# Pairwise bilinear products: fields transposed in pairs, x loaded thirteen tiles ahead, bias as rows, eight packed units of W

**Trace summary.** The page is one execution under the profiler, slowest core; times in us unless marked ns, Lnnn a source line. Parts: engine busy times, 40 slices in busy tenths (PEclk is TensorE's granted clock), DMA queues, the critical chain, the costliest instruction groups (busy, mean ns, idle before and its releaser), DMA issues.

```text
span 244.4 us, 3945 instructions
## 1 busy us (share of the span) xinstructions
PE 211.1 (86%) x1317; PEld 171.4 (70%) x1342; DVE 164.6 (67%) x328; ACT 145.4 (60%) x239; POOL 183.6 (75%) x164
## 2 busy tenths in 40 slices
PE   7898999999999999999699998989898989993000
PEld 2576888888888888878578786868687878762000
DVE  5885877878787878777557777767676867685000
ACT  4698876666667676766537675757567574621000
POOL 7012999999999999998939898897979797565000
PEclk9999999999999999999979999999999999999555
DMA  6998899999999999999999999999999999999940
GB/s 230 348 331 268 322 378 372 405 426 408 409 425 428 429 422 446 405 423 425 426 423 433 431 419 441 406 444 405 438 416 441 410 440 410 440 407 427 425 204 21
DMA packets 15048, 95.34 MB, mean 390 GB/s; under 512 B 2101, under 2 KB 3125, under 8 KB 11445
## 3 DMA queue, kind: packets, MB, share of 16 engines
q1 hardware_dynamic: 14757, 94.79, 94.5%
q10 hardware_dynamic: 272, 0.31, 0.4%
HBM read 9.82 MB, written 85.20 MB: 389 GB/s over the span
## 4 chain that ended last, share of the span: by engine, by line
PE 43%; DMA 32%; POOL 6%; issue 3%; DVE 3%; ACT 3%; POOLq 1%; SPq 1%; DVEq 0%
DMA out_dram<-out_sb 29%; PE slot L534 19%; PE slot L526 15%; PE turned L518 7%; POOL out_sb L282 6%; ACT t_sb L354 2%; DVE out_sb L443 2%; DMA b_sb<-in_L_rec_b_dram 2%; PE slot L564 2%; DMA bias_rows<-b_parts 1%; POOLq L127 1%; SPq L221 1%; DVE W_stack L428 1%; ACT W_stack L326 0%; ACT W_stack L317 0%
## 5 line engine op out<-in xcount | busy, mean ns | idle before, releaser
L443 DVE TENSOR_TENSOR out_sb<-slot,x_sb 128x544 f32<-128x544 f32 (+18 forms) x306 | 151.3, 553 | 56.0 <-PE slot L534 41.6
L534 PE MATMUL slot<-W_stack,x_stack 128*128 128x512 f32 (+15 forms) x560 | 141.7, 364 | 0.0
L282 POOL TENSOR_TENSOR out_sb<-t_sb,x_sb 128x768 f32<-128x768 f32 (+3 forms) x94 | 119.3, 1290 | 27.1 <-ACT t_sb L354 26.4
L526 PE MATMUL slot<-bias_rows,ones 128*128 128x512 bf16 (+1 forms) x311 | 105.0, 385 | 9.1 <-DVE out_sb L443 7.9
L534 PEld LDWEIGHTS slot<-W_stack,x_stack 128*128 128x128 f32 x560 | 98.2, 193 | 12.2
L518 PE MATMUL turned<-ident_r,x_parts 128*128 128x128 f32 x400 | 101.5, 324 | 0.7 <-DVE x_parts L423 0.7
L346 ACT ACTIVATE x_stack<-turned 128x512 fp32r<-128x512 f32 (+1 forms) x112 | 60.7, 551 | 44.6 <-PE turned L518 44.4
L518 PEld LDWEIGHTS turned<-ident_r,x_parts 128*128 128x128 f32 x400 | 76.0, 196 | 2.4 <-issue 1.1
L272 POOL TENSOR_TENSOR x_parts<-x_sb,x_parts 128x448 fp32r<-128x448 f32 (+2 forms) x60 | 62.0, 1048 | 12.1 <-ACT x_parts L338 11.9
L354 ACT ACTIVATE t_sb<-slot 128x1024 f32<-128x1024 f32 x47 | 48.3, 1027 | 25.0 <-PE slot L534 23.3
L526 PEld LDWEIGHTS slot<-bias_rows,ones 128*128 128x128 bf16 x336 | 31.2, 97 | 30.0 <-DVE out_sb L443 10.4
(11 more groups left out here) (19 smaller groups left out, 10.7 us busy)
## 6 DMA issues: line engine op xcount, KB each, us to landing
out_dram<-out_sb SPq DMA_DIRECT2D x12, 2816.0 KB, 17.5
out_dram<-out_sb SPq DMA_DIRECT2D x13, 1504.0 KB, 17.9
out_dram<-out_sb SPq DMA_DIRECT2D x13, 880.0 KB, 19.7
x_sb<-in_r_x_dram SPq DMA_DIRECT2D x16, 416.0 KB, 6.2
out_dram<-out_sb SPq DMA_DIRECT2D x3, 1280.0 KB, 9.0
out_dram<-out_sb SPq DMA_DIRECT2D x3, 720.0 KB, 7.4
out_dram<-out_sb SPq DMA_DIRECT2D x3, 576.0 KB, 10.3
out_dram<-out_sb SPq DMA_DIRECT2D x2, 784.0 KB, 8.9
```

What stands on the lines that cost most here:

```text
L282: last = nc.gpsimd.tensor_tensor(out_sb[t % 2][:, a:a + w], t_sb[n % 2][:, at:at + w], x_sb[t % RING][:, i + 1:F, :].rearrange("p f d -> p ...
L443: last = nc.vector.tensor_tensor(out_sb[t % 2][:, a:a + w], slot[use_of(t, u) % SLOTS][:, at:at + w], x_sb[t % RING][:, i + 1:F, :].rearra ...
L526: nc.tensor.matmul(slot[use_of(t, u) % SLOTS][:, lo:hi], ones[:, n // 3, :], bias_rows[:, at:at + hi - lo], start=True, stop=False)
L534: done = nc.tensor.matmul(slot[use_of(t, u) % SLOTS][:, a:z], x_stack[:, place[i] * P:(place[i] + 1) * P], W_stack[:, unit_at[u] + a:unit_ ...
```

**Timings so far.**

| | before |
|---|---|
| time, median of 3 | 245.43 us (245.39 to 246.28) |
| the profiled execution's own time | 246.18 us |
| its span | 244.4 us |
| TensorE matmul busy | 211.1 us (86%) |
| VectorE busy | 164.6 us (67%) |
| ScalarE busy | 145.4 us (60%) |
| GpSimd busy | 183.6 us (75%) |
| ScalarE, high parts of x (L338) | 32.4 us, 64 instructions |
| TensorE, transposes of x (L518) | 101.5 us, 400 instructions |
| DMA moved | 95.34 MB, mean 390 GB/s |
| HBM read, written | 9.82 MB, 85.20 MB |

**Task.**

```python
def _L0_rec_ref(x, W, b):            # x: 2048 x 26 x 32, W: 325 x 32 x 32, b: 325 x 32
    _I, _J = np.triu_indices(26, k=1)
    v_i = x[:, _I, :]
    v_j = x[:, _J, :]
    t = jnp.einsum('bpd,ped->bpe', v_i, W) + b[None, :, :]
    return t * v_j                   # 2048 x 325 x 32
```

**Modification.** Eight units of W, not six, are packed; GpSimd, not ScalarE and VectorE, makes their high and low parts, in the place of units 8 and 9 of `W_stack`. Two neighbouring fields of x are transposed by one matmul, and ScalarE copies each half of the transposes twice, to both halves of the partitions of `x_stack`. `x_parts` holds each part once. The x ring has 13 tiles, and all 13 are asked for ahead of the first store. Tile 0 is stored in 9 pieces and tile 1 in 5 (before: 17, 9, 9 and 5 for tiles 0 to 3). The bias arrives as 21 rows of 512 columns at partitions 0, 64 and 96, and VectorE makes its three parts in place. The order of the work in tile 0 and in the loops of GpSimd, ScalarE and TensorE is adapted. The core of the diff:

```diff
-SPREAD = (4, 5, 6, 7, 8, 9)
-GROUP = 3 * BANK
-GROUPS = -(-COLS // GROUP)
-B_COLS = 96
-B_ROWS = GROUPS * GROUP // B_COLS
+SPREAD = (1, 3, 4, 5, 6, 7, 8, 9)
+ORDER = (0, 2, *SPREAD, 10)
+GROUPS = -(-COLS // BANK)
+B_AT = (0, 64, 96)
...
-    SLOTS, T_BANKS, RING = 3, 2, 9
-    AHEAD, AFTER = 4, {7: (4, 5), 12: (6,), 16: (7, 8)}
+    SLOTS, T_BANKS, RING = 3, 2, 13
...
+    TURNS = [(8, 10, 6, 12), (4, 14, 2, 16), (0, 18, 20, 22), (24,)]
+    HALVES = [(0, 0), (0, 1), (1, 1), (1, 0), (2, 1), (2, 0), (3, 0)]
+    NT, NH = len(TURNS), len(HALVES)
...
+    PIECES = [(6, 14), (0, 6), (14, F - 1)]
...
     STORES = [(5, 4, 15), (9, 0, 4), (10, 15, F - 1)]
-    THIRD = [(2, 7, 12), (5, 4, 7), (5, 12, 15), (9, 0, 4), (10, 15, F - 1)]
-    SECOND = [(2, 7, 12), (4, 5, 7), (4, 12, 14), (5, 4, 5), (5, 14, 15), (7, 2, 4), (9, 0, 2), (9, 15, 17), (10, 17, F - 1)]
-    FIRST = [(0, 8, 9), (0, 10, 11), (1, 7, 8), (1, 11, 12), (2, 9, 10), (3, 6, 7), (3, 12, 13), (5, 4, 5), (5, 14, 15),
-             (4, 5, 6), (4, 13, 14), (7, 2, 4), (7, 15, 17), (9, 0, 1), (10, 18, F - 1), (8, 1, 2), (8, 17, 18)]
+    SECOND = [(2, 7, 12), (5, 4, 7), (5, 12, 15), (9, 0, 4), (10, 15, F - 1)]
+    FIRST = [(2, 7, 12), (4, 5, 7), (4, 12, 14), (5, 4, 5), (5, 14, 15), (7, 2, 4), (9, 0, 2), (9, 15, 17), (10, 17, F - 1)]
     CHUNKS = [(4, 15), (0, 4), (15, F - 1)]
...
-        x_parts = [sb(f"x_parts{h}", [P, F - 1, PARTS, D], fp32r) for h in range(2)]
+        x_parts = [sb(f"x_parts{h}", [P, F - 1, 2, D], fp32r) for h in range(2)]
...
+        bias_rows = sb("bias_rows", [P, BANK], bf16)
...
+            at = unit_at[SPREAD[-1] - (PACKS - 1 - j) % 2] + part * BANK
+            return W_stack[:, at:at + BANK]
...
             load_pack(sp, 0)
+            load_pack(sp, 1)
             load_w(sp, 2)
-            load_w(sp, 3)
-            load_w(sp, 4)
-            sp.wait_ge(bias_zero, 1)
-            for part, done in enumerate((1, 3, 4)):
-                sp.wait_ge(b_split, done)
-                sp.dma_start(bias_rows[part:part + 3 * GROUPS - 2:3, :], b_parts[:, part, :]).then_inc(bias_in, 16)
-            load_pack(sp, 1)
             load_x(sp, 1)
             load_pack(sp, 2)
-            load_w(sp, 5)
-            for t in range(2, AHEAD):
+            load_pack(sp, 3)
+            load_w(sp, 3)
+            for t in range(2, RING):
                 load_x(sp, t)
             for t in range(TILES):
-                for n, (u, lo, hi) in enumerate(stores_of(t)):
-                    if t == 0:
-                        for k in AFTER.get(n, ()):
-                            load_x(sp, k)
+                for u, lo, hi in stores_of(t):
...
+            def pack_high(j):
+                if j >= 2:
+                    pool.wait_ge(parts_out, 2 * (j - 1))
+                pool.wait_ge(pack_in[j], 16)
+                nc.gpsimd.tensor_copy(pack(HIGH, j), raw(j)).then_inc(pack_high_done, 1)
+            def pack_low(j):
+                pool.wait_ge(pack_high_done, j + 1)
+                nc.gpsimd.tensor_tensor(pack(LOW, j), raw(j), pack(HIGH, j).bitcast(fp32), ALU.subtract
+                                        ).then_inc(pack_low_done, 1)
...
+            for j in range(PACKS):
+                pack_high(j)
+                pack_low(j)
...
-            def x_empty(t, c):
+            def stack(t, h):
                 if t >= TILES:
                     return
-                n = len(TURNS[c]) * P
-                at = place[TURNS[c][0]] * P
+                c, odd = HALVES[h]
+                n = len(TURNS[c])
+                at = place[TURNS[c][0]]
+                half = P // 2
+                src = turned[(t * NT + c) % T_BANKS][odd * half:(odd + 1) * half, 0:n * P]
                 act.wait_ge(x_turned, t * NT + c + 1)
-                nc.scalar.activation(x_stack[:, at:at + n], turned[(t * NT + c) % T_BANKS][:, 0:n],
-                                     ACT.Copy).then_inc(x_stacked, 1)
+                for k in range(2):
+                    done = nc.scalar.activation(
+                        x_stack[k * half:(k + 1) * half, :].rearrange("p (f r) -> p f r", r=P)[:, at + odd:min(at + 2 * n, F - 1):2, :],
+                        src.rearrange("p (f r) -> p f r", r=P), ACT.Copy)
+                done.then_inc(x_stacked, 1)
...
+            dve.wait_ge(b_in, 16)
+            nc.vector.tensor_copy(bias_rows[:, :], b_sb).then_inc(b_split, 1)
+            for n, at in enumerate(B_AT[1:]):
+                low = slice(at, P)
+                dve.wait_ge(b_split, 2 * n + 1)
+                nc.vector.tensor_tensor(b_sb[low, :], b_sb[low, :], bias_rows[low, :], ALU.subtract).then_inc(b_split, 1)
+                dve.wait_ge(b_split, 2 * n + 2)
+                nc.vector.tensor_copy(bias_rows[low, :], b_sb[low, :]).then_inc(b_split, 1)
...
-                at = TURNS[c].index(i) * P
-                done = nc.tensor.matmul(turned[j % T_BANKS][:, at:at + P], x_parts[t % 2][:, i, :, :].rearrange("p r d -> p (r d)"),
-                                        ident_r[:, :], start=True, stop=True)
+                done = nc.tensor.matmul(turned[j % T_BANKS][0:n, at:at + P], x_parts[t % 2][:, i:i + n // (2 * D), :, :]
+                                        .rearrange("p f r d -> p (f r d)"), ident_r[:, :], start=True, stop=True)
...
+    groups = _np.pad(bias[order].reshape(COLS), (0, GROUPS * BANK - COLS)).reshape(GROUPS, BANK)
+    rows = _np.zeros((P, BANK), dtype=bias.dtype)
+    for at in B_AT:
+        rows[at:at + GROUPS] = groups
...
-        'L0_rec_b': _np.ascontiguousarray(_np.pad(bias[order].reshape(COLS), (0, GROUPS * GROUP - COLS)).reshape(B_ROWS, B_COLS)),
+        'L0_rec_b': rows,
```

More of the change, by code:

```diff
@@ L33, in unit_pairs @@
 def unit_pairs():
-    return [first_col(i) // D + k for fields, _ in UNITS for i in fields for k in range(F - 1 - i)]
+    return [first_col(i) // D + k for u in ORDER for i in UNITS[u][0] for k in range(F - 1 - i)]
 def lay_out(w):
     at = [0]
-    for fields, _ in UNITS:
-        at.append(at[-1] + sum(width(i) for i in fields))
-    lo, hi = at[SPREAD[0]], at[SPREAD[-1] + 1]
+    for u in ORDER:
+        at.append(at[-1] + sum(width(i) for i in UNITS[u][0]))
+    lo, hi = at[ORDER.index(SPREAD[0])], at[ORDER.index(SPREAD[-1]) + 1]
     pieces = w[:, lo:hi].reshape(D, (hi - lo) // (4 * BANK), 4, BANK)
@@ L56, in pairwise_bilinear_kernel @@
     NU = len(UNITS)
-    SLOTS, T_BANKS, RING = 3, 2, 9
-    AHEAD, AFTER = 4, {7: (4, 5), 12: (6,), 16: (7, 8)}
+    SLOTS, T_BANKS, RING = 3, 2, 13
     unit_cols = [sum(width(i) for i in fields) for fields, _ in UNITS]
-    unit_at = [sum(unit_cols[:u]) for u in range(NU)]
+    unit_at = [sum(unit_cols[v] for v in ORDER[:ORDER.index(u)]) for u in range(NU)]
     assert all(n <= 2 * BANK for n in unit_cols)
@@ L67, in pairwise_bilinear_kernel @@
     FIRST_GPS = (4, 8)
[L69 to L78, removed]
+    USES = [("unit", 0), ("parts", 1), ("parts", 3), ("unit", 1), ("unit", 2), ("parts", 4), ("unit", 3), ("parts", 5), ("unit", 4),
+            ("parts", 6), ("unit", 5), ("parts", 7), ("unit", 6), ("parts", 8), ("unit", 7), ("parts", 9), ("unit", 8), ("unit", 9), ("unit", 10)]
+    TURNS = [(8, 10, 6, 12), (4, 14, 2, 16), (0, 18, 20, 22), (24,)]
+    HALVES = [(0, 0), (0, 1), (1, 1), (1, 0), (2, 1), (2, 0), (3, 0)]
+    NT, NH = len(TURNS), len(HALVES)
+    PAIR_AT = [i for pairs in TURNS for i in pairs]
+    place = {i + k: 2 * n + k for n, i in enumerate(PAIR_AT) for k in range(2)}
+    turn_of = {i + k: c for c, pairs in enumerate(TURNS) for i in pairs for k in range(2)}
+    stack_of = {i: HALVES.index((turn_of[i], i % 2)) for i in range(F - 1)}
+    PIECES = [(6, 14), (0, 6), (14, F - 1)]
     NP = len(PIECES)
     piece_of = {i: p for p, (lo, hi) in enumerate(PIECES) for i in range(lo, hi)}
-    W_STEPS = [(0, BANK), (BANK, 2 * BANK)] + [(unit_at[u], unit_at[u] + unit_cols[u]) for u in range(1, NU) if u not in SPREAD]
+    W_STEPS = [(0, BANK), (BANK, 2 * BANK)] + [(unit_at[u], unit_at[u] + unit_cols[u]) for u in (2, 10)]
     NW = len(W_STEPS)
-    step_of = {u: u + 1 if u < SPREAD[0] else u + 1 - len(SPREAD) for u in range(NU) if u not in SPREAD}
+    step_of = {0: 1, 2: 2, 10: 3}
     PACKED = len(SPREAD) * 2 * BANK // 4
@@ L90, in pairwise_bilinear_kernel @@
     HIGH, LOW = 0, 1
[L91 removed]
     STORES = [(5, 4, 15), (9, 0, 4), (10, 15, F - 1)]
[L95 to L98 removed]
+    SECOND = [(2, 7, 12), (5, 4, 7), (5, 12, 15), (9, 0, 4), (10, 15, F - 1)]
+    FIRST = [(2, 7, 12), (4, 5, 7), (4, 12, 14), (5, 4, 5), (5, 14, 15), (7, 2, 4), (9, 0, 2), (9, 15, 17), (10, 17, F - 1)]
     CHUNKS = [(4, 15), (0, 4), (15, F - 1)]
     chunk_of = {i: c for c, (lo, hi) in enumerate(CHUNKS) for i in range(lo, hi)}
[L103 removed]
+    USUAL_TURNS = [2, 2, 0, 0, 1, 2, 1, 1, 1, 2, 1]
     WARM_UP = 16
     def stores_of(t):
[L107 removed]
+        return FIRST if t == 0 else SECOND if t == 1 else STORES
     def chunk_stores(t, c):
@@ L134, in pairwise_bilinear_kernel @@
```

(186 more changed lines are left out.)

8 lines of the change are left out of this document (2 added, 6 removed).

**Predicted.** The prediction took the stores, paced by the slowest DMA engine, as the bound. Ahead of them, 1.4 us (bytes), some 2.5 (early loads) and 2 to 3 (stores) made about 7 us: 238.5 us, between 235 and 243.5.

**Effect.** New time over old: 1.004, so close to no change.

| | before | after |
|---|---|---|
| time, median of 17 runs each | 245.84 us (245.38 to 246.43) | 247.06 us (245.47 to 247.81) |
| ratio, 95% interval | | 1.004 (1.0023 to 1.0057) |
| profiled execution: time, span | 246.18, 244.4 us | 247.72, 245.8 us |
| TensorE matmul busy | 211.1 us | 200.0 us |
| ScalarE busy | 145.4 us (60%) | 196.3 us (80%) |

The kernel became slower by 0.4%, where 238.5 us was forecast. The last two rows are the case in short: up to the first store of tile 1 the kernel after takes 6.7 us longer, and from there to the end 5.3 us less.

A forecast was written before the change was run, and what follows sets the result against it.

The forecast's parts named there:

- What bounds the kernel: Second half: stores bound the kernel, at the slowest DMA engine's pace of 13.07 us a tile, 209 us for sixteen tiles.
- The loads ahead: Start: twelve x tiles loaded behind tile 0 fill the queues until about 22 us, winning some 2.5 us.
- 1.4 us for fewer bytes: Ahead of the paced stores: packing units 1 and 3, less the added bias rows, moves 0.57 MB less, saving 1.4 us.
- 2 to 3 us for fewer, longer stores: Tiles 0 and 1: 14 stores instead of 26, of longer rows, save 2 to 3 us.
- The step that failed: Start: x loads bridge to the first large store at about 22 us, taking back the idle queue of 15 to 30.
- 12 to 13 us of ScalarE's work a tile: Each tile: ScalarE's transpose copies, t_sb copies and high parts take 12 to 13 us, just under 13.07 us.
- worst case: ScalarE's chain takes 14 us a tile: tile 0 done at 33 us, end about 252 us; little weight, slower 0.08.
- The way to a slower end that it named: ScalarE's chain, with two transpose banks between it and TensorE, takes 14 us a tile, about 252 us; little weight.

**Why the prediction was wrong.**

The main cause of the outcome: tiles 0 and 1 are computed later. The first store of tile 1 is issued at 44.18 us instead of 37.49, and the DMA queues, which are what bounds this kernel, stand empty meanwhile (12 GB/s at 27 to 30 us, 191 at 35 to 40). That costs 6.7 us, and it outweighs the 5.3 us won between that store and the end. The largest part of it is ScalarE's second copy of the transposes (each half now goes to both halves of the partitions of `x_stack`) in just these two tiles: with the second copy left out from tile 2 on the kernel took 245.4 us, with it left out in tiles 0 and 1 too it took 241.4 us, and tile 1's first store went out 3.6 us earlier.

- **What bounds the kernel: right.** The forecast said that the stores pace the later tiles at 13.07 us a tile. With the second copy left out from tile 2 on, ScalarE had 3.9 us less work in each of fourteen tiles, and the kernel was only 1.3 to 1.7 us faster; VectorE began to wait for old stores again. One sixteenth of the DMA still runs on alone at the end, at 30 GB/s.
- **The loads ahead: right in kind, sized too low.** The forecast gave them 2.5 us. With nine tiles of x asked for ahead of the stores instead of thirteen, and nothing else changed, the kernel took 250.7 us instead of 247.1, so they bring 3.6 us. From tile 1's first store to the end the kernel before needs 206.9 us, the kernel after 201.6, and this one 205.7: the four extra tiles carry 4.1 of the 5.3 us. The forecast's other two terms, 1.4 us for fewer bytes and 2 to 3 us for fewer, longer stores, were not tried by themselves. HBM reads fell from 9.82 to 9.26 MB, the bytes that were forecast; for the 2 to 3 us no run shows a price.
- **The step that failed: "Twelve x tiles behind tile 0 keep the queues full until about 22 us, when the first large store is ready; that takes back the idle queue of 15 to 30 us, some 2.5 us."** The queues were full until 24 us, and the first store was issued at 20.5. But one store of 1.3 MB doesn't feed them for long, and the next one was issued only at 29.1 us, when GpSimd's first product of tile 0 was done; GpSimd had begun it at 26.50 us instead of 22.78, and its next at 34.96 instead of 28.73. So the idle time of 15 to 30 us was moved to 24 to 30 us, and a second hole opened at 35 to 45 us, for which the sum had no term: it put what the change adds to tiles 0 and 1 at nothing, and that was 6.7 us. The forecast named 33 us as tile 0's end, and only within its worst case; tile 0's last product was done at 37.5 us, against 32.1 in the kernel before.
- **ScalarE: right work, wrong stage.** The forecast said 12 to 13 us of ScalarE's work a tile, which fits under the 13.07 us of a tile of stores; the trace shows 12.6, and from tile 2 on it fits but for 1.3 us over the whole run. In tiles 0 and 1 there are no stores to hide behind. There eight copies for spreading W, instead of six, stand in the same queue (1.02 us each), and from 28 to 44 us ScalarE was idle for 0.7 us only. The copy of tile 1 on which GpSimd waited began at 40.48 us instead of 33.79.
- **Missed: VectorE's start.** One wide copy for the bias matmuls' weights (2.95 us) and the splitting of the bias on rows of 512 columns (6.09 to 10.42 us) stand ahead of the splitting of W. With the middle and low parts of the bias left out the first store of tile 1 went out at 40.66 us and the kernel took 243.9 us; of the 3.5 us gained on that store, 2.3 are the bias parts' and 1.2 the clock's (below). One of the subtractions for them took 1.64 us where the one before it, on twice the rows, took 0.69. In that time GpSimd, which now splits the packed W, ran a subtraction of its own from 7.79 to 9.11 us; VectorE's ended at 9.66, 0.55 us after it. The Trainium skill, "SBUF — State Buffer", section "SBUF: two separate sides", says that a VectorE operation with two SBUF inputs and a GpSimd operation that reads SBUF share one pair of ports that whoever starts first holds for its whole instruction. The trace agrees, with the 0.55 us, about what such a subtraction takes alone; no run moved GpSimd's work away.
- **Missed: the clock.** In the profiled execution TensorE was idle for 2.22 us before the bias, and its granted clock was 0.50 (1.2 GHz) from 12 to 18 us. With ten more warm-up matmuls in that gap it was 1.00 there, tile 1's first store went out 1.2 us earlier, the runs lay within 0.2 us of each other instead of 2.3, and the median was 246.4 us, 0.6 lower. Why the fastest of the kernel's own runs (245.5 us) lie under that is not shown.
- **The way to a slower end that it named,** ScalarE at 14 us a tile and 252 us, was the right engine but not the way: it went at 12.6 us a tile, and the slower end came by the time until tile 1's first store.

With the second copy and the lower bias parts both left out, tile 1's first store went out at 37.66 us, where it was before the change, and the kernel took 239.9 us, inside the range that was forecast. So the gain behind that store was there; tiles 0 and 1 spent it. That kernel leaves out work that the result needs, so it shows where the time went and is no way to win it. How much of the delay is due to packing units 1 and 3 (two more spreads on TensorE and ScalarE, and splits on GpSimd), to the new order of the work in tile 0, or to its larger first stores was not tried: the removals above account for nearly all of the 6.7 us, but other parts may add to it and take from it in equal measure.

**What to carry to other kernels.**

In a kernel bound by its stores, price a change twice: once against the pace of the stores in the steady part, and once in the first tiles, where every microsecond until the stores flow without a break is paid in full. Work moved to an engine that has slack on average can be on the critical path there; look at that engine's idle time in that stretch. Loading ahead is worth what it would cost later (here 1 us a tile), as long as the compute that feeds the first stores isn't delayed. And a chain that is 48% one engine says what ended last, not what a faster engine there is worth: here the next limit was 1.3 us behind.

**What the runs showed of the hardware.**

- A ScalarE copy of 64 x 512 from PSUM took 589 ns, one of 128 x 512 took 596: half the rows saved nothing. Transposing in pairs took TensorE's transposes from 400 to 208 and ScalarE's copies of them from 112 (60.7 us) to 224 (121.8 us).
- VectorE's copy of 128 x 2688 bf16 with a broadcast input took 2.95 us, 1.1 ns a column.
- In 17 executions of the kernel after, the mean granted clock of TensorE lay between 0.947 and 0.966 and the time between 245.5 and 247.8 us; each of the seven with 0.947 took 247.7 us or more. In the profiled one of these TensorE had been idle for 2.22 us before the clock fell to 0.50. With that wait filled by matmuls, ten executions lay within 0.2 us. The wait didn't always bring the fall: an execution of a kernel that is the same up to tile 1, idle for 2.03 us there, kept 1.00.
